# Two dequantising products each on VectorE and GpSimd, four exponential sets and four staging buffers

## The edit

One of GpSimd's three products of a part in a1 moves to VectorE. HELD goes from 3 to 4 and the staging buffers from 2 to 4 for each element; the new ones lie in w[1], where weights of the second block land later, and the loads of these weights wait for all transposes of a2. The tables of durations and offsets are new: of 474 offsets before and 475 after, 32 are equal. Two bounds for the dummy matmuls go up.

```diff
-RING, HELD = 3, 3
+RING, HELD, STAGES = 3, 4, 4
...
-    "clock load x 0": -0.14, "clock load x 1": 1.68, "clock rows None 0": -5.06, "clock weights a1 0": 3.11,
...
-FILL, FILLED, WINDOW, ENOUGH, MUST, SLACK, MOST = 0.215, 0.176, 3.413, 2.0, 1.12, 0.3, 6
+FILL, FILLED, WINDOW, ENOUGH, MUST, SLACK, MOST = 0.215, 0.176, 3.413, 2.2, 1.25, 0.3, 6
...
-                before = [("sync", "turn", a, divmod(n - 2, 2), p)] if n >= 2 else []
+                before = [("sync", "turn", a, divmod(n - STAGES, 2), p)] if n >= STAGES else []
...
         def e_part(a, u, i, p):
-            n = (2 * u + i) % HELD
-            return area(p, 1024 + 1024 * n, 1024 if a is A1 else 8 * CTX)
+            n, size = (2 * u + i) % HELD, 1024 if a is A1 else 8 * CTX
+            return area(p, 1024 + 1024 * n, size) if n < 3 else w[1][:, FF1 + 1024 * p:FF1 + 1024 * p + size]
 
         def staged(u, i, p):
-            n = 2 * p + (2 * u + i) % 2
-            return w3[:, 512 * n:512 * n + 512].bitcast(BF16)
+            n = (2 * u + i) % STAGES
+            home, first = (w3, 512 * (2 * p + n)) if n < 2 else (w[1], FF1 + 1024 * BATCH + 512 * (2 * p + n - 2))
+            return home[:, first:first + 512].bitcast(BF16)
...
                     def chunk(name, c, p):
+                        if name in ("swiglu", "late"):
+                            for p in range(BATCH):
+                                for n in range(2 * len(A2.units)):
+                                    eng.wait_ge(*turned_in[p][n % STAGES].at((A2.name, *divmod(n, 2), p)))
                         if name == "late":
-                            for p in range(BATCH):
-                                for i in range(2):
-                                    eng.wait_ge(*turned_in[p][i].at((A2.name, len(A2.units) - 1, i, p)))
...
                         if a is A1:
-                            for h in range(1, 4):
+                            for h in range(2, 4):
                                 e = e_part(a, u, i, p)[:, h * TOKENS:(h + 1) * TOKENS]
                                 ins = eng.tensor_scalar(e, e, rsum[:, r, h:h + 1], MAGIC, ALU.mult, ALU.add)
                             ins.then_inc(*probs_ready_p.next((a.name, u, i, p)))
...
-                        e = e_part(a, u, i, p)[:, 0:TOKENS]
-                        eng.tensor_scalar(e, e, rsum[:, r, 0:1], MAGIC, ALU.mult, ALU.add).then_inc(*probs_ready_v.next((a.name, u, i, p)))
+                        for h in range(2):
+                            e = e_part(a, u, i, p)[:, h * TOKENS:(h + 1) * TOKENS]
+                            ins = eng.tensor_scalar(e, e, rsum[:, r, h:h + 1], MAGIC, ALU.mult, ALU.add)
+                        ins.then_inc(*probs_ready_v.next((a.name, u, i, p)))
...
-                        if 2 * u + i >= 2:
-                            eng.wait_ge(*turned_in[p][i].at((a.name, *earlier(u, i), p)))
+                        if 2 * u + i >= STAGES:
+                            eng.wait_ge(*turned_in[p][(2 * u + i) % STAGES].at((a.name, *earlier(u, i), p)))
                         eng.tensor_scalar(staged(u, i, p), e_part(a, u, i, p), -MAGIC, 255.0, ALU.add, ALU.min).then_inc(*converted_v.next(key))
```

More of the change, by code:

```diff
@@ L106 @@
-    "tensor b_weigh mh late 3": -0.21, "tensor base None 0": 1.26, "tensor base None 1": -0.9, "tensor compose None 0": -0.1,
[4 rows of a table removed]
-    "tensor down geglu 0": 4.07, "tensor down geglu 1": -3.33, "tensor hidden geglu 0": 1.7, "tensor hidden geglu 1": 0.34,
-    "tensor keys a1 1": 3.07, "tensor keys sa 0": 0.15, "tensor kv None 0": 0.26, "tensor kv None 1": 0.24,
-    "tensor norm ln1 0": -1.09, "tensor norm ln1 1": 0.24, "tensor norm ln2 0": 7.5, "tensor norm ln2 1": -6.91,
-    "tensor norm ln3 0": 6.05, "tensor norm ln3 1": 3.17, "tensor norm sa_n 0": -1.38, "tensor out a1 0": 4.07,
@@ L115 @@
-    "tensor out a1 1": -0.89, "tensor out a2 0": 0.19, "tensor out a2 1": -6.11, "tensor out3 None 0": 4.44,
-    "tensor out3 None 1": 5.73, "tensor preload None 0": -5.6, "tensor queries a1 0": -8.39, "tensor queries a1 1": 3.21,
-    "tensor queries a2 0": 0.76, "tensor queries a2 1": -3.81, "tensor queries3 None 0": -0.09,
-    "tensor residual3 None 0": 0.2, "tensor residual_out None 1": 10.05, "tensor scores a1 0": 0.97,
-    "tensor scores a1 1": 1.27, "tensor scores a2 0": -1.14, "tensor scores a2 1": 6.04, "tensor scores sa 0": -1.26,
@@ L171 @@
-    "vector residual geglu 0": 7.49, "vector round a2 0": 4.25, "vector round a2 1": 3.91, "vector scale3 None 0": 1.29,
-    "vector scale3 None 1": 1.82, "vector shift sa 0": 1.46, "vector state None 0": 1.59, "vector turn3 None 0": -0.11,
-    "vector turn3 None 1": -0.07, "vector turn3 None 2": 4.17, "vector turn3 None 3": -5.27, "vector values a1 1": -0.36,
+    "clock lag None 1": 2.14, "clock load x 0": -1.29, "clock rows None 0": 0.51, "clock weights a1 0": 2.53,
+    "clock weights a2 0": -1.98, "clock weights ca 0": -2.76, "clock weights drive 0": 4.24, "clock weights geglu 0": -3.71,
@@ new lines @@
+    "clock weights mh 0": -7.19, "pool b_bias lnq late 1": -0.33, "pool b_bias lnq late 2": -1.85, "pool b_bias lnu 0": -1.5,
+    "pool b_bias lnu late 2": 9.08, "pool b_bias lnu late 3": -1.6, "pool b_masked mh 0": 2.1,
+    "pool b_masked mh late 1": -1.71, "pool b_rstd ca_n 0": -0.42, "pool b_rstd ca_n late 1": 0.17,
+    "pool b_rstd ca_n late 2": 5.8, "pool b_rstd ca_n late 3": 0.64, "pool b_rstd lnq 0": -0.35,
+    "pool b_rstd lnq late 1": 0.93, "pool b_rstd lnq late 2": -0.7, "pool b_rstd lnu 0": 0.15,
@@ new lines @@
+    "pool b_rstd lnu late 1": -0.13, "pool b_rstd lnu late 2": 0.56, "pool b_rstd lnu late 3": -0.76,
+    "pool b_rstd mlp_n 0": -0.15, "pool b_rstd mlp_n late 1": 3.34, "pool b_rstd mlp_n late 2": 0.64,
+    "pool b_rstd mlp_n late 3": 4.53, "pool bias ln1 0": 1.41, "pool bias ln1 1": 6.54, "pool bias ln2 0": 7.43,
+    "pool bias ln2 1": 0.91, "pool bias ln3 0": -0.93, "pool bias ln3 1": 2.3, "pool bias3 None 0": -2.03,
+    "pool bias3 None 1": 0.31, "pool bias3 None 2": -3.21, "pool bias3 None 3": -0.27, "pool blank None 0": 1.6,
@@ new lines @@
+    "pool probs a1 0": 0.55, "pool probs a1 1": 1.36, "pool probs a2 0": -0.7, "pool probs a2 1": 5.59,
+    "pool rstd ln1 0": -3.48, "pool rstd ln1 1": -2.67, "pool rstd ln2 0": 0.22, "pool rstd ln2 1": -3.1,
+    "pool rstd ln3 0": 4.19, "pool rstd ln3 1": -4.49, "pool rstd lnc 1": -1.84, "pool rstd sa_n 0": 2.39,
+    "pool rstd3 None 0": -2.12, "pool rstd3 None 1": -0.22, "pool spread a1 0": -1.65, "pool spread a1 1": 0.54,
+    "pool spread a2 1": 8.02, "pool state None 0": -1.91, "scalar b_drive None 0": -0.2, "scalar b_exps ca 0": 3.44,
@@ new lines @@
+    "scalar b_exps ca late 1": -0.28, "scalar b_exps ca late 2": 7.99, "scalar b_exps ca late 3": 3.39,
+    "scalar b_exps mh 0": -2.65, "scalar b_exps mh late 2": 0.02, "scalar b_exps mh late 3": -0.08,
+    "scalar b_hidden swiglu 0": 7.24, "scalar b_hidden swiglu late 1": 1.37, "scalar b_hidden swiglu late 2": 0.15,
+    "scalar b_hidden swiglu late 3": -0.01, "scalar b_norm ca_n 0": -0.17, "scalar b_norm ca_n late 2": 1.25,
+    "scalar b_norm ca_n late 3": 1.5, "scalar b_norm lnq 0": -4.5, "scalar b_norm lnu 0": -0.62,
@@ new lines @@
+    "scalar b_norm mlp_n 0": 4.8, "scalar b_normalise ca_n 0": -5.61, "scalar b_normalise ca_n late 1": 0.78,
+    "scalar b_normalise ca_n late 2": -8.51, "scalar b_normalise mlp_n 0": 0.35, "scalar b_queries ca 0": -2.76,
+    "scalar b_queries ca late 1": 3.15, "scalar b_queries ca late 2": 0.19, "scalar b_queries ca late 3": 2.22,
+    "scalar b_queries mh 0": 5.7, "scalar b_squares ca_n 0": 0.85, "scalar b_squares ca_n late 1": -1.02,
+    "scalar b_squares ca_n late 2": -0.26, "scalar b_squares ca_n late 3": -4.34, "scalar b_squares mlp_n 0": 3.43,
@@ new lines @@
+    "scalar compose None 0": 9.72, "scalar context_keys a2 0": -0.37, "scalar context_keys a2 1": -0.08,
[3 rows of a table added]
+    "scalar exp_table None 0": -0.84, "scalar exps a1 0": 1.83, "scalar exps a1 1": 1.39, "scalar exps a2 0": 7.9,
+    "scalar exps a2 1": 3.71, "scalar exps sa 0": -0.15, "scalar exps sa 1": -1.75, "scalar exps3 None 0": -3.53,
+    "scalar exps3 None 1": 1.59, "scalar hidden geglu 0": 9.11, "scalar hidden geglu 1": 2.04, "scalar keys a1 1": 0.5,
+    "scalar keys sa 0": 0.07, "scalar keys sa 1": -3.38, "scalar norm ln1 1": 2.73, "scalar norm ln2 0": 0.14,
@@ new lines @@
+    "scalar norm ln2 1": 0.7, "scalar norm ln3 0": 3.75, "scalar norm ln3 1": -3.3, "scalar norm lnc 0": -0.56,
+    "scalar norm sa_n 0": -0.69, "scalar norm sa_n 1": 2.22, "scalar normalise sa_n 0": 0.89,
+    "scalar normalise sa_n 1": -0.31, "scalar outputs a1 0": 0.86, "scalar outputs a1 1": -0.82, "scalar outputs a2 0": 0.71,
+    "scalar outputs a2 1": 8.26, "scalar outputs3 None 0": 0.63, "scalar outputs3 None 1": 2.95,
+    "scalar queries a1 0": -2.05, "scalar queries a1 1": 1.37, "scalar queries a2 0": 1.55, "scalar queries a2 1": 1.12,
@@ new lines @@
```

(89 more changed lines are left out.)

103 lines of the change are left out of this document (9 added, 94 removed), and 30 rows, old and new, of the table LATER.

## What the kernel has to compute

```python
def _fq(x, delta, zp, n_bits):
    xi = _round_ste(x / delta) + zp
    xq = jnp.clip(xi, 0.0, 2.0 ** n_bits - 1.0)
    return (xq - zp) * delta
...
    sim = jnp.einsum('bhid,bhjd->bhij', _fq(q, dq, 128.0, 8), _fq(k, dk, 128.0, 8)) * SCALE
    attn = jax.nn.softmax(sim, axis=-1)
    out = jnp.einsum('bhij,bhjd->bhid', _fq(attn, dw, 0.0, 8), _fq(v, dv, 128.0, 8))
...
h1 = _ln(x, ln1_g, ln1_b)
x = _attn(h1, h1, a1_wq, a1_wk, a1_wv, a1_wo, a1_bo, d_q1, d_k1, d_v1, d_w1) + x
```

## Where the time went without the edit

| what | value |
| --- | --- |
| time, median of 3 runs | 442.64 us (442.44 to 446.06) |
| profiled execution: time, span of its slowest core | 442.53 us, 440.4 us |
| TensorE busy | 404.6 us (92%) |
| VectorE busy | 242.6 us (55%) |
| ScalarE busy | 208.1 us (47%) |
| GpSimd busy | 96.3 us (22%) |
| dummy matmuls L1280 | 57.9 us, x410 |
| chain of work that ended last | PE 71%, DVE 11%, ACT 10%, issue 4%, POOL 3% |

### One profiled run, no edit

How to read it: one execution, slowest core, us unless ns; L and a number is a source line. 1 busy time by engine, 2 the same in 40 slices (tenths; PEclk the granted TensorE clock), 3 DMA queues, 4 the chain that set the end, 5 groups by cost and what they waited for, 6 DMA issues and landing times.

```text
span 440.4 us, 16784 instructions; the slowest of 8 cores (436.2 to 440.4 us)
## 1 busy us (share of the span) xinstructions
PE 404.6 (92%) x7386; PEld 307.2 (70%) x7386; DVE 242.6 (55%) x584; ACT 208.1 (47%) x712; POOL 96.3 (22%) x152
## 2 busy tenths in 40 slices
PE   8999579989999999899989998999999999999994
PEld 8778468878888887556779895866766755664552
DVE  2589988876851038945447536474473373200375
ACT  1389986444543415485651431343353343333682
POOL 5556766342511000000100332001101101100001
PEclk9999979999999999999998999999999999999999
DMA  8956644431289201000000000000000000000001
GB/s 226 333 212 98 97 88 81 121 71 25 48 249 291 72 2 24 1 1 2 3 3 3 4 3 3 4 4 4 4 4 6 3 4 3 4 5 3 1 1 48
DMA packets 30134, 23.83 MB, mean 54 GB/s; under 512 B 26326, under 2 KB 28272, under 8 KB 28912
## 3 DMA queue, kind: packets, MB, share of 16 engines
q1 hardware_dynamic: 29920, 21.73, 19.2%
q10 hardware_dynamic: 144, 1.05, 0.9%
HBM read 15.43 MB, written 0.52 MB: 36 GB/s over the span
## 4 chain that ended last, share of the span: by engine, by line
PE 71%; DVE 11%; ACT 10%; issue 4%; POOL 3%; DVEq 0%; ACTq 0%; POOLq 0%
PE psum L1721 30%; PE psum L1280 6%; PE psum L1683 6%; PE psum L1726 5%; PE psum L1525 5%; ACT work L2778 4%; PE psum L1697 3%; PE psum L1534 2%; DVE nmp L2263 2%; PE psum L1594 2%; PE psum L1619 1%; ACT work L2805 1%; PE psum L1870 1%; PE psum L2076 1%; POOL work L1436 1%
## 5 line engine op out<-in xcount | busy, mean ns | idle before, releaser
L1721 PE MATMUL psum<-w_l 128*32 128x128 f32 (+5 forms) x2536 | 115.5, 277 | 2.3 <-issue 2.3
L2925 ACT ACTIVATE scanned<-psum 64x2 f32<-64x2 f32 x255 | 42.7, 167 | 84.9 <-PE psum L1721 82.1
L1721 PEld LDWEIGHTS psum<-w_l 128*32 128x32 f32 x2536 | 69.1, 110 | 5.9 <-issue 4.0
L1721 PEld LDWEIGHTS psum<-scanned,a_pad 128*32 128x32 f32 x1032 | 38.4, 108 | 44.2 <-ACT scanned L2925 36.0
L1280 PE MATMUL psum<-cw 128*128 128x128 f32 x410 | 57.9, 289 | 8.9 <-ACT work L2778 7.2
L1280 PEld LDWEIGHTS psum<-cw 128*128 128x128 f32 x410 | 50.9, 196 | 16.9 <-ACT work L2778 8.6
L1721 PE MATMUL psum<-scanned,a_pad 128*32 128x2 f32 (+1 forms) x1032 | 59.9, 181 | 1.7 <-issue 0.8
L1445 POOL TENSOR_TENSOR brstd<-bms,half 128x1 f32<-128x1 f32 x16 | 8.7, 548 | 148.4 <-DVE bms L2366 63.5
L2778 ACT ACTIVATE work<-psum,nbias,qs 128x256 f32<-128x256 f32 x64 | 35.3, 561 | 1.4 <-DVE w L2335 0.4
L1436 POOL TENSOR_SCALAR work<-work,rsum 128x256 f32<-128x256 f32 x48 | 31.2, 664 | 10.5 <-DVE rsum L2311 10.5
L1683 PE MATMUL psum<-hT,w_l 128*128 128x256 f32 x128 | 28.4, 380 | 0.8 <-ACT hT L2661 0.8
(11 more groups left out here) (256 smaller groups left out, 731.6 us busy)
## 6 DMA issues: line engine op xcount, KB each, us to landing
w_l<-in_w_l SPq DMA_DIRECT2D x5, 1024.0 KB, 9.7
w_l<-in_w_l SPq DMA_DIRECT2D x1, 3072.0 KB, 19.9
w_l<-in_w_l SPq DMA_DIRECT2D x1, 2048.0 KB, 18.7
w_l<-in_w_l ACTq DMA_DIRECT2D x1, 1024.0 KB, 7.4
w<-in_w_l SPq DMA_DIRECT2D x1, 1024.0 KB, 8.0
rows<-in_rows SPq DMA_DIRECT2D x1, 768.0 KB, 6.2
x_res<-in_x SPq DMA_DIRECT2D x2, 256.0 KB, 7.4
w_l<-x_res SPq DMA_DIRECT2D x4, 128.0 KB, 6.7
```

What stands on the lines that cost most here:

```text
L1721: mm = eng.matmul(out[cut], weights[:, cut], moving, start=start, stop=stop, skip_group_check=True)
L2925: eng.activation(G[0:STATE, :, n + 1], zs[s][0:STATE, n, :], ACT.Silu) \
```

## Expected

VectorE and ScalarE were taken to bound the first attention. Its terms, 2.3 - 0.7 - 0.4 - 1.3 = -0.1 us, and 2.6 us from the new order took 442.6 to 439.9, say 440 us; 433 to 447 us in 8 cases of 10.

## On the chip

The edit cost 1.2% of the run time.

The change makes the kernel slower: 448.8 us in the median of 4 runs (448.15 to 451.17) against 444.35 us (442.44 to 449.08) for the kernel before, ratio 1.0117 with a 95% interval of 1.006 to 1.0174. Repeated twice on other chips it gave 1.0071 (1.0029 to 1.0113) and 1.0123 (1.0087 to 1.0158). The ratios leave out executions that took over 1.5% longer than the fastest of their kernel, or in which the cores of one half of the chip had a lower clock and took longer. The profiled execution took 449.15 us, and the span of its slowest core was 447.1 us.

What follows compares the result with a forecast made beforehand.

Steps and rivals of the forecast that it cites:

- Two engines share the bound of the first attention: In the first attention, 22 to 63 us, VectorE is busy 36.14 and ScalarE 36.43 of 41 us, GpSimd only 26.07.
- 7.2 us more for VectorE: In the first attention's sixteen parts, the moved product adds 7.2 us; VectorE has 4.9 us idle, so about 2.3 us lost.
- GpSimd ends each part 0.7 us sooner: In the first attention, giving up a product gains 0.7 us, counted once, behind the last exponentials.
- The buffers remove 0.4 us of waiting: In the first attention, the fourth set and added staging buffers gain 0.4 us, ScalarE's whole wait for buffer-freeing conversions.
- The clock from 50 to 60 us holds higher, 1.3 us: In the first attention, new filler bounds and order may raise TensorE's clock from 0.83, an estimated gain of 1.3 us.
- A fresh fit closes a quarter of the 10.5 us: From 140 to 300 us TensorE is idle 10.5 us; the new order was estimated to win back 2.6 us.
- The forecast of 449 us for the slower side: All 7.2 us of VectorE's first-attention work land on the path, the order wins nothing; slower by over 1%: chance 0.19.

## Looking back

### Why the prediction was wrong

The forecast was 440 us, a gain of 0.6%; the kernel became 1.17% slower (0.7 to 1.2% in two repetitions). The main cause is in a place that the forecast did not look at. In the newly fitted order TensorE loses its full clock in the last attention, on some of the cores, and the slowest core sets the time. The forecast's sum had no term for this stretch and so took its clock as unchanged, without a reason. From the last step of the scan to the end such a core needs 33.5 to 35.1 us, the others 28.9. Four dummy matmuls more at that point, and nothing else, took the ratio from 1.0123 to 1.0007 on one chip. In the profiles of five runs with the end as the change has it, 20 of 40 cores show the drop; in three with the further dummies, none of 24. The second cause is smaller: the gated MLP begins 2.4 us later, and all of that stands already at the end of the first attention.

Point by point:

- **Two engines share the bound of the first attention, and GpSimd isn't one of them.** Right. Moving the product in the old order, and nothing else, took a third of these products off GpSimd and made the kernel slower by 0.96%, with the gated MLP beginning 3.7 us later. The stretch was read too short, though: the sixteen parts do not end at 63 us. Before the change the last exponential comes at 69.7 us and the last conversion at 75.9 us.
- **7.2 us more for VectorE, of which its 4.9 us of idle time take most, so 2.3 us too much.** The work was right (14.1 us of products instead of 7.2). The idle time was taken from 22 to 63 us, while the products of all sixteen parts run from 28 to 75 us. From 22 to 76 us, on the same core, VectorE had 54 - 47.5 = 6.5 us idle, which would leave 0.7 us by the forecast's own sum. What the product costs depends on the order: 3.7 us in the order of before, 0.6 to 1.4 us in the new one, where on one chip the kernel with the product back on GpSimd begins its MLP at 112.1 us instead of 112.9. The new order lets the work run on behind the last exponentials: from 63 to 90 us VectorE is busy 26.16 of 27 us.
- **GpSimd ends each part 0.7 us sooner, which counts once.** Hardly any of it came. From the last exponential to the last conversion it is 6.1 us with the change, 6.2 us before, and 5.9 us with the change's order and the product back on GpSimd. With the product moved in the old order it is 7.5 us. The conversions queue behind VectorE's other work, not behind GpSimd: on core 1 of the changed kernel the chain of work from 60 to 80 us runs through VectorE and has no piece of GpSimd.
- **The buffers remove 0.4 us of waiting.** That this term is small was right, in the one order where it was tried. With the product moved and the order of before, four sets and four staging buffers brought the last exponential from 71.9 to 70.6 us, but the last conversion stayed at 79.4 us and the MLP began no sooner (114.4 against 114.2). What they are worth in the new order was not tried.
- **The clock from 50 to 60 us holds higher, 1.3 us.** It did hold there, at 1.00 on all eight cores, but the drop only moved to 30 to 50 us, and on some cores it got deeper: 0.83 from 22 to 63 us on core 7, against 0.96. In the three profiles of the change, the 8 of 24 cores with that 0.83 have their last conversion at 79.6 to 80.5 us and begin the MLP at 113.8 to 114.7 us. The others have it at 76.1 to 78.0 us and begin at 111.5 to 113.5.
- **A fresh fit closes a quarter of the 10.5 us that TensorE is idle from 140 to 300 us, 2.6 us.** Of the terms in the sum this one failed most. From the MLP's first matmul to the first step of the scan it was 164.7 us before and 165.3 us with the change, and the 255 steps took 133.3 instead of 132.7 us. TensorE was busy 150.68 us from 140 to 300 us on core 7, against 149.74 before, and nothing got shorter by it. Only the end is shorter, 28.9 instead of 29.8 us, and only where the clock holds.

The row of before for the whole stretch of the sixteen parts, in the columns length, TensorE, weight loads, VectorE, ScalarE, GpSimd, granted clock and DMA:

```profile
22.00:76.00 54.00, 45.08 (x345) 36.79 (x343) 47.52 (x106) 46.12 (x158) 36.02 (x56) 0.94 0.56 115
```

The forecast of 449 us for the slower side came close to 448.8 by luck, as it got there by another way: it put all 7.2 us of VectorE's new work on the path, of which the runs found about one in the new order. The late drop stood nowhere in it. The row was there to be read: before the change one of eight cores, core 6, had 0.62 and 0.70 from 415 to 425 us and needed 32.1 us for the end instead of 29.8. In the same columns:

```profile
415.00:420.00 5.00, 4.83 (x37) 2.65 (x40) 3.27 (x10) 4.27 (x20) 0.00 (x0) 0.62 0.02 3
420.00:425.00 5.00, 5.00 (x44) 2.19 (x36) 2.66 (x4) 4.03 (x18) 0.00 (x0) 0.70 0.00 0
```

Even with the product back on GpSimd the new order begins the MLP 1.0 to 1.8 us later than before. This too stands at the end of the first attention: the last conversion is 0.9 to 1.9 us late in these three runs. Most of it lies in the cores that lose the clock early. The 10 of 24 cores with 0.83 from 22 to 63 us have that conversion at 78.9 to 79.3 us. The other 14 have it at 76.1 us in the mean, against 75.9 before. That the clock is the cause there, and not a mark of something else, was not tried.

The order of the second attention changed as well, and that did not delay the MLP in the mean. All four parts of its first element now stand ahead of the second element's residual, which the fourth set allows. On core 7 of the changed kernel GpSimd's products (L1443) and the step of the norm that it gives VectorE (L1404):

```profile
89.29 3.85 POOL L1443 TENSOR_TENSOR work<-work,rsum 128x616 f32<-128x616 f32 x3 [6.79 <-DVE rsum L2314]
93.24 2.43 POOL L1443 TENSOR_TENSOR w_l<-w_l,rsum 128x616 f32<-128x616 f32 x1
98.18 0.71 POOL L1404 TENSOR_TENSOR rstd<-ms,half 128x2 f32<-128x2 f32 x1 [2.51 <-DVE ms L2174]
```

Before, that step came at 90.47 us, after the third product and ahead of the fourth; now VectorE waits for the fourth product, and the step comes at 98.18. Yet from the last conversion to the MLP it is 34.7 us with the change, 34.7 before, and 34.6 to 34.8 with the product back.

What stays open: why the clock falls late on some cores and not on others, as the gap of 0.79 us is in both kinds; whether the new order or the new bounds for the dummy matmuls made that gap, as no run changed the bounds alone; and the exact shares, since the ratio of the change alone varied from 1.0071 to 1.0123 by chip. With the late dummies the time was equal to that of before within its interval (1.0007, 0.9973 to 1.004), but the mean span of the cores over the executions behind this ratio was still 2.3 us longer (440.8 against 438.5 us): for the most part the first stage's loss (the MLP begins 1.8 us later in its profile), which all cores share; why so little of it shows in the time of the slowest core was not looked into.

### What to carry to other kernels

A kernel on eight cores is as slow as its slowest, so look at every core's clock by stretch, before and after: a stretch in which one core of eight already loses its clock is where a new order may make it three or six. When an order is fitted anew, check the dummies at the places where TensorE waits for the exponentials of the last stage; putting them ahead of a matmul that wasn't yet needed cost next to nothing here (28.9 to 29.1 us for the end against 28.8 to 29.0). And before moving work onto an engine that shares the bound, price it in the order that will run: here the same product cost 3.7 us in one order and 0.6 to 1.4 in another.

### What the runs showed of the hardware

The clock of TensorE fell after a stretch in which it was busy 3.90 of 5 us, with idle pieces of 0.79 and 0.31 us, and stayed at 0.50 for some 15 us although it was then busy throughout. On other cores the same instructions with 3.87 of 5 us busy kept 1.00, so the busy time alone doesn't tell the cores apart. In the three runs with four more dummies it was busy 4.56 to 4.88 of these 5 us, and no core lost the clock.

GpSimd's product over 128 x 616 took 1.22 us each time on the first three sets, also beside VectorE's sums (L2309), and 2.43 us on the fourth of the first element. VectorE's rounding of the other three ran in that time, as the timeline of VectorE on core 7 shows:

```profile
93.35 1.25 DVE L2330 TENSOR_SCALAR work<-work 128x616 f32<-128x616 f32 x3
95.70 0.48 DVE L2330 TENSOR_SCALAR w_l<-w_l 128x616 f32<-128x616 f32 x1 [1.11 <-POOL w_l L1443]
```

The Trainium skill, "GPSIMD Engine Reference", section 8, "Key points", says that GpSimd shares its SBUF interfaces with VectorE and that VectorE's two-port modes and its instructions with two SBUF inputs contend with it. The trace agrees in that the product doubled where the two overlapped; on the second element, where the fourth product overlapped only one rounding of 0.48 us, it took 1.49 us. Whether the rounding runs in such a mode isn't seen in the trace. That the place of the fourth set adds nothing was not tried, but in the kernel before, where no set lies among the weights, one product beside one rounding took 1.49 us too.
